# R^T over 125 partitions, with the bias term as its 126th row and without Q

### Which function is being tuned?

```
d_u = clip(1 + R.sum(axis=1), 1e-8) ** -0.5
d_i = clip(1 + R.sum(axis=0), 1e-8) ** -0.5
item_feats = item_features @ feat_w + feat_b
fu = d_u[:, None] * user_emb
fi = d_i[:, None] * item_feats
support_u = d_u[:, None] * (fu + R @ fi)
support_i = d_i[:, None] * (fi + R.T @ fu)
y = (support_u @ gcn_w + gcn_b) @ (support_i @ gcn_w + gcn_b).T
```

### Which lines change?

Q, bS and the row-wise copy of gb go away. The term gb * (rdeg * du) becomes one more row of the product with R^T in chunk 0: Z gets gb as its 126th row (through a 126th column of X before the transposes), and R^T gets rdeg * du, turned by TensorE, copied out by VectorE and placed in partition 125 by two small DMAs for pairs 0 to 5 and two for pairs 6 and 7, issued by ScalarE. The users' own term duEW is turned directly: pairs 0 to 3 ahead of aggregations 3 and 4, the others at the start of their propagation. R^T and the column sums go over 125 partitions, without the spreading and its matrix of places; XN is dropped, and X serves both uses.

```diff
             sp.dma_start(FT[:, :], item_feat_T).then_inc(s_feat, 16)
             for t in range(6, TILES):
                 load(t)
-            sp.dma_start(spread[:, :], item_places).then_inc(s_spread, 16)
             for j in range(PAIRS):
-                sp.dma_start(RT[:, j, :, :, :], ratings_T[j]).then_inc(s_RT[j], 16)
+                sp.dma_start(RT[0:IC, j, :, :, :], ratings_T[j]).then_inc(s_RT[j], 16)
 
             for j in range(PAIRS - 2):
                 for s in range(2):
...
                 nc.scalar.activation(scores_out(j, x, 0), PB[SLOTS[n % 3][0]][:, 0:HALF], ACT.Copy,
                                      scale=du[:, 2 * j:2 * j + 1]).then_inc(s_Y[0], 1)
 
+            def placed(n):
+
+                k, first = ROW_PAIRS[n], sum(ROW_PAIRS[:n])
+                act.wait_ge(s_rows, n + 1)
+                for s in range(2):
+                    nc.scalar.dma_start(RT[IC:IC + 1, first:first + k, 0, s, :],
+                                        rows[n][k * s:k * s + k, :]).then_inc(s_placed[n], 16)
+
+            placed(0)
             act.wait_ge(s_du, PAIRS)
             act.wait_ge(s_rsum, TILES)
             propagated(0)
             act.wait_ge(s_V3, 1)
             nc.scalar.activation(Vo[:, :], V3[:, :], ACT.Identity, bias=gb).then_inc(s_Vo, 1)
             propagated(1)
+            placed(1)
             evict(0, 0)
             evict(0, 1)
             propagated(2)
...
 
             def degrees_scaled(n):
 
-                tiles = slice(8 * n, 8 * n + 8)
-                pool.wait_ge(s_du, 4 * n + 4)
-                nc.gpsimd.tensor_tensor(sdeg[:, tiles], rdeg[:, tiles], du[:, tiles], ALU.mult).then_inc(s_sdeg, 1)
-
-            def biased(n, first, k):
-
-                tiles = slice(first, first + k)
-                nc.gpsimd.tensor_tensor(bS[:, tiles, :], gb_row.unsqueeze(1).to_broadcast([P, k, H]),
-                                        sdeg[:, tiles].unsqueeze(2).to_broadcast([P, k, H]),
-                                        ALU.mult).then_inc(s_bS, 1)
-                pool.wait_ge(s_bS, n + 1)
-                nc.gpsimd.tensor_tensor(Q[:, tiles, :], bS[:, tiles, :], duEW[:, tiles, :],
-                                        ALU.add).then_inc(s_Q, 1)
-
-            for j in range(4):
+                k, first = ROW_PAIRS[n], sum(ROW_PAIRS[:n])
+                tiles = slice(2 * first, 2 * first + 2 * k)
+                pool.wait_ge(s_du, first + k)
+                nc.gpsimd.tensor_tensor(sdeg[n][:, :, :], rdeg[:, tiles].rearrange("p (j s) -> p s j", s=2),
+                                        du[:, tiles].rearrange("p (j s) -> p s j", s=2), ALU.mult).then_inc(s_sdeg, 1)
+
+            for j in range(ROW_PAIRS[0]):
                 inverse_roots(j)
                 scaled(j)
             degrees_scaled(0)
-            for j in range(4, PAIRS - 1):
+            for j in range(ROW_PAIRS[0], PAIRS - 1):
                 inverse_roots(j)
                 scaled(j)
             inverse_roots(PAIRS - 1)
             pool.wait_ge(s_cdeg, 1)
             nc.gpsimd.tensor_tensor(di[:, :], cdeg[:, :], half_neg[:, 0:CH], ALU.pow).then_inc(s_di, 1)
-            pool.wait_ge(s_small, 16)
-            pool.wait_ge(s_sdeg, 1)
-            pool.wait_ge(s_duEW, PAIRS - 1)
-            biased(0, 0, 4)
-            biased(1, 4, 4)
             degrees_scaled(1)
-            pool.wait_ge(s_sdeg, 2)
-            pool.wait_ge(s_duEW_last, 1)
-            biased(2, 8, 8)
 
         @block.vector
         def _(dve):
...
                 dve.wait_ge(s_R[t], 16)
             nc.vector.reduce_sum(grown, R[:, FIRST:FIRST + 2, :].rearrange("p t (b i) -> p b i t", b=2),
                                  AX.X).then_inc(s_grown, 1)
+            dve.wait_ge(s_small, 16)
+            nc.vector.tensor_copy(X[:, :, IC], gb.to_broadcast([P, CH // 2])).then_inc(s_gb, 1)
             dve.wait_ge(s_fw_mm, 1)
             nc.vector.tensor_copy(FW[:, :], PB[B_X][:, 0:H + 1]).then_inc(s_fw, 1)
             added(4)
             added(5)
             dve.wait_ge(s_X_mm, 1)
             dve.wait_ge(s_fw, 1)
-            items = PB[B_X][:, 0:HALF]
-            nc.vector.tensor_scalar(XT[:, :].rearrange("p (c a r) -> p c a r", a=STRIPES, r=ONE),
-                                    bass.AP(items.tensor, items.offset,
-                                            [list(items.ap[0]), [IC, CH // 2], [STEP, STRIPES], [1, ONE]]),
+            nc.vector.tensor_scalar(X[:, :, 0:IC], PB[B_X][:, 0:HALF].rearrange("p (c i) -> p c i", i=IC),
                                     FW[:, H:H + 1], None, ALU.add).then_inc(s_X, 1)
             for t in range(6, LATE):
                 added(t)
 
+            def rows_out(n):
+                k = ROW_PAIRS[n]
+                dve.wait_ge(s_rows_mm, n + 1)
+                nc.vector.tensor_copy(rows[n][:, :], PB[B_X][0:2 * k, 0:P]).then_inc(s_rows, 1)
+
+            rows_out(0)
             dve.wait_ge(s_cs_mm, 1)
             nc.vector.transpose(csum[:, :, :].rearrange("p k q -> p (k q)"),
                                 PB[B_CS][:, 0:CH * ONE]).then_inc(s_csum, 1)
...
 
             dve.wait_ge(s_di, 1)
             dve.wait_ge(s_XT, 1)
-            nc.vector.tensor_tensor(Z[:, :, :].rearrange("p (b c) h -> p c b h", b=2),
-                                    PB[B_XT][:, 0:CH * H].rearrange("p (c b h) -> p c b h", b=2, h=H),
-                                    di[:, :].rearrange("p (b c) -> p c b", b=2).unsqueeze(3)
-                                    .to_broadcast([P, CH // 2, 2, H]), ALU.mult).then_inc(s_Z, 1)
+            nc.vector.tensor_tensor(Z[0:IC + 1, :, :].rearrange("p (b c) h -> p c b h", b=2),
+                                    PB[B_XT][0:IC + 1, 0:CH * H].rearrange("p (c b h) -> p c b h", b=2, h=H),
+                                    di[0:IC + 1, :].rearrange("p (b c) -> p c b", b=2).unsqueeze(3)
+                                    .to_broadcast([IC + 1, CH // 2, 2, H]), ALU.mult).then_inc(s_Z, 1)
             dve.wait_ge(s_DI, 1)
-            dve.wait_ge(s_XN, 1)
-            nc.vector.tensor_tensor(V1[:, :], PB[B_DI][:, 0:HALF], XN[:, :], ALU.mult).then_inc(s_V1, 1)
+            nc.vector.tensor_tensor(V1[:, :].rearrange("p (c i) -> p c i", i=IC),
+                                    PB[B_DI][:, 0:HALF].rearrange("p (c i) -> p c i", i=IC), X[:, :, 0:IC],
+                                    ALU.mult).then_inc(s_V1, 1)
             dve.wait_ge(s_V1, 1)
             dve.wait_ge(s_G, 1)
             nc.vector.tensor_tensor(V2[:, :], PB[B_G][:, 0:HALF], V1[:, :], ALU.add).then_inc(s_V2, 1)
...
 
             def features_by_item():
                 pe.wait_ge(s_X, 1)
+                pe.wait_ge(s_gb, 1)
                 for c in range(CH // 2):
-                    last = nc.tensor.transpose(PB[B_XT][:, c * P:(c + 1) * P], XT[:, c * P:(c + 1) * P], ident)
+                    last = nc.tensor.transpose(PB[B_XT][0:IC + 1, c * P:(c + 1) * P], X[:, c, :], ident)
                 last.then_inc(s_XT, 1)
 
             def item_scales():
                 pe.wait_ge(s_di, 1)
-                pe.wait_ge(s_spread, 16)
                 for c in range(CH // 2):
                     for b in range(2):
                         k = CH // 2 * b + c
                         last = nc.tensor.matmul(PB[B_DI][H * b:H * b + H, c * IC:(c + 1) * IC],
-                                                di[:, k:k + 1].to_broadcast([P, H]), spread[:, :],
+                                                di[0:IC, k:k + 1].to_broadcast([IC, H]), ident[0:IC, 0:IC],
                                                 start=True, stop=True, skip_group_check=True)
                 last.then_inc(s_DI, 1)
 
             def users_own(j):
 
-                pe.wait_ge(s_Q, 1 if j < 2 else 2 if j < 4 else 3)
-                last = nc.tensor.matmul(PB[B_U[group_of[j] % 2]][:, column_of(j):column_of(j) + P],
-                                 Q[:, 2 * j:2 * j + 2, :].rearrange("p s h -> p (s h)"), ident,
-                                 start=False, stop=True, is_transpose=True, skip_group_check=True)
-                return last
+                if j < PAIRS - 1:
+                    pe.wait_ge(s_duEW, j + 1)
+                else:
+                    pe.wait_ge(s_duEW_last, 1)
+                nc.tensor.matmul(PB[B_U[group_of[j] % 2]][:, column_of(j):column_of(j) + P],
+                                 duEW[:, 2 * j:2 * j + 2, :].rearrange("p s h -> p (s h)"), ident,
+                                 start=(j < 2), stop=False, is_transpose=True, skip_group_check=True)
+
+            def degrees_by_user(n):
+
+                pe.wait_ge(s_sdeg, n + 1)
+                if n > 0:
+                    pe.wait_ge(s_rows, n)
+                k = ROW_PAIRS[n]
+                nc.tensor.transpose(PB[B_X][0:2 * k, 0:P], sdeg[n][:, :, :].rearrange("p s j -> p (s j)"),
+                                    ident).then_inc(s_rows_mm, 1)
 
             def propagate(g):
                 pairs = GROUPS[g]
...
```

(76 more changed lines are left out.)

### What did one profiled run look like?

How to read it: one execution, slowest core, us unless ns; L and a number is a source line. 1 busy time by engine, 2 the same in 40 slices (tenths; PEclk the granted TensorE clock), 3 DMA queues, 4 the chain that set the end, 5 groups by cost and what they waited for, 6 DMA issues and landing times.

```text
span 55.8 us, 1014 instructions
## 1 busy us (share of the span) xinstructions
PE 46.9 (84%) x371; PEld 25.6 (46%) x371; DVE 26.5 (48%) x41; ACT 28.0 (50%) x57; POOL 17.4 (31%) x37
## 2 busy tenths in 40 slices
PE   3999796968949699999999999999999999993000
PEld 3224393532323233546896464646464865750000
DVE  0000048887999884234894800691049329058000
ACT  4419119684999999700051802691069249157000
POOL 2000602638087577699999200000000000000000
PEclk9999999999999999999999999999999999999995
DMA  0799999999999999999999999999961997897970
GB/s 0 157 387 340 372 368 402 405 411 402 409 392 409 405 395 431 435 401 423 423 423 423 423 425 422 407 397 435 422 275 47 404 409 288 322 366 310 374 286 6
DMA packets 6052, 19.84 MB, mean 356 GB/s; under 512 B 800, under 2 KB 1696, under 8 KB 6048
## 3 DMA queue, kind: packets, MB, share of 16 engines
q1 hardware_dynamic: 5904, 19.59, 89.3%
q10 hardware_dynamic: 144, 0.19, 0.9%
HBM read 13.64 MB, written 6.14 MB: 355 GB/s over the span
## 4 chain that ended last, share of the span: by engine, by line
PE 55%; DMA 16%; SPq 11%; DVE 3%; issue 3%; POOL 2%; ACT 0%; POOLq 0%
PE PB L447 20%; PE PB L466 18%; DMA R<-ratings 16%; PE PB L382 10%; SPq L130 7%; DVE Y L352 3%; PE PB L432 3%; PE PB L391 3%; POOL du L237 1%; SPq L141 1%; PE PB L424 1%; SPq L138 1%; SPq L135 1%; SPq L134 1%; POOL duEW L243 1%
## 5 line engine op out<-in xcount | busy, mean ns | idle before, releaser
L179 ACT ACTIVATE Y<-R 128x750 f32<-128x750 f32 x16 | 13.3, 829 | 6.2 <-DMA R<-ratings 5.8
L352 DVE TENSOR_SCALAR Y<-PB,du 128x375 f32<-128x375 f32 x16 | 9.7, 608 | 11.7 <-PE PB L466 11.5
L382 PE MATMUL PB<-R,duEW 128*64 128x375 f32 x64 | 11.6, 489 | 2.4 <-POOL duEW L243 2.4
L447 PE MATMUL PB<-RT,Z 128*64 128x128 f32 (+1 forms) x144 | 11.7, 312 | 0.0
L196 ACT ACTIVATE Y<-PB,du 128x375 f32<-128x375 f32 x16 | 9.2, 574 | 3.2 <-PE PB L466 2.6
L447 PEld LDWEIGHTS PB<-RT,Z 128*64 128x64 f32 x144 | 8.5, 137 | 3.7 <-issue 2.1
L190 ACT COPY U<-PB 128x128 f32<-128x128 f32 (+1 forms) x6 | 1.8, 302 | 13.2 <-PE PB L432 13.2
L292 DVE TENSOR_TENSOR PB<-PB,R 128x750 f32<-128x750 f32 x8 | 7.6, 945 | 0.6
L382 PEld LDWEIGHTS PB<-R,duEW 128*64 128x64 f32 x64 | 4.0, 135 | 8.0 <-POOL duEW L243 4.6
L466 PE MATMUL PB<-Vo,U 64*128 64x375 f32 x32 | 6.8, 501 | 0.0
L466 PE MATMUL PB<-Vs,U 64*128 64x375 f32 x32 | 6.5, 482 | 0.0
(11 more groups left out here) (42 smaller groups left out, 29.5 us busy)
## 6 DMA issues: line engine op xcount, KB each, us to landing
RT<-ratings_T SPq DMA_DIRECT2D x8, 768.0 KB, 17.2
R<-ratings SPq DMA_DIRECT2D x16, 375.0 KB, 8.3
scores<-Y SPq DMA_DIRECT2D x6, 750.0 KB, 4.5
scores<-Y SPq DMA_DIRECT2D x5, 187.5 KB, 3.2
FT<-item_feat_T SPq DMA_DIRECT2D x1, 375.0 KB, 7.4
scores<-Y SPq DMA_DIRECT2D x1, 375.0 KB, 2.7
WET<-weights_emb_T SPq DMA_DIRECT2D x1, 320.0 KB, 4.7
WET<-weights_emb_T SPq DMA_DIRECT2D x1, 256.0 KB, 5.0
```

The lines of the kernel that those rows point to most:

```text
L179: nc.scalar.activation(Y[:, t % 8 * ITEMS:(t % 8 + 1) * ITEMS], R[:, t, :], ACT.Identity, accum_out=rsum[:, t:t + 1]).then_inc(s_rsum, 1)
L352: nc.vector.tensor_scalar(scores_out(j, x, 1), PB[SLOTS[n % 3][1]][:, 0:HALF], du[:, 2 * j + 1:2 * j + 2], None, ALU.mult).then_inc(s_Y[1], 1)
L382: last = nc.tensor.matmul(PB[B_G][H * b:H * b + H, 0:HALF], duEW[:, t, :], R[:, t, b * HALF:(b + 1) * HALF], start=(t == 0), stop=(t == TI ...
L447: nc.tensor.matmul(bank[H * s:H * s + H, at:at + k * P], Z[:, c, :], RT[:, first:first + k, c, s, :], start=(g < 2 and c == 0), stop=False ...
```

### How long did it take before?

| | before |
|---|---|
| time, median of 2 runs | 58.26 us (58.18 to 58.35) |
| profiled execution: time, span | 57.97 us, 55.8 us |
| TensorE matmul busy | 46.9 us, 84% |
| TensorE weight loads | 25.6 us, 46% |
| ScalarE, VectorE, GpSimd busy | 28.0, 26.5, 17.4 us |
| bytes read and written in HBM | 13.64 MB, 6.14 MB |
| R^T transfers | 8 of 768 KB, median 17.2 us from issue to landing |

### What did the forecast say?

Five DMA engines were to bound the kernel: other loads to 19.6 us, R^T 46.8 us to 66.4, stores 15.4 us to 81.8, landing 0.3 and overhead 2.2 to 84.3; predicted 84.0 us, range 79 to 87 (8 in 10).

### What happened to the run time?

The edit cost 47.6% of the run time.

| | before | after |
|---|---|---|
| time, median | 58.13 us (57.94 to 58.40, 10 runs) | 85.83 us (85.61 to 88.53, 11 runs) |
| ratio after to before | | 1.476, 95% interval 1.473 to 1.480 |
| profiled execution: time, span | 57.97 us, 55.8 us | 86.15 us, 84.1 us |
| packets in the main queue | 5904 | 5648 |

The account below looks back on a forecast made before the run.

Parts of the forecast that it names:

- the step that carried the forecast: R^T loads: 125 rows run on five of 16 DMA engines, moving 131 GB/s in place of 412 to 426.
- The sum: One of the five engines: other loads to 19.6 us, R^T to 66.4, stores to 81.8, landing and overhead to 84.3.
- The small DMAs priced at nothing: Placing the bias row: only a propagation's last chunk wants it and the rows exist early, so no cost.
- The transposes priced at 0.9 us: Propagations: four of eight duEW transposes stay inside, so about 0.9 us of the Q transposes' 1.8 us goes.
- The strongest way to the other side: R^T loads shared over all 16 engines, TensorE bounds as before, 57.3 us; within 2% of before had 7%.

### Why was the prediction right, and where it missed?

**The main cause, and the step that carried the forecast.** The forecast was that R^T loads of 125 rows run on five of the 16 DMA engines, since 5 is the largest number up to 16 that divides 125, and that the kernel becomes bound by those five. It was right: the time went from 58.13 to 85.83 us. With 125 rows as the only change to the kernel before, the time was 86.44 us, beside 58.55 for that kernel on the same chip, with R^T at 133 GB/s, a DMA share of 0.32 and five completion packets per transfer. With the rest of the change but 128 rows it was 58.98 us. The Trainium skill, "DMA: Bandwidth & Descriptors", section "Why a DMA increments its semaphore by 16 and not by 1", states that rule of the largest divisor. The runs agree with it at 125 rows (5 engines), 126 (14), 120 (15) and 64 (16), by their packet counts.

**The sum.** It took one of the five engines and added its work: other loads to 19.6 us, R^T to 66.4, its sixteenth of the stores to 81.8, and 84.3 as the time. The packet records of the changed kernel have each term. R^T began at 20.5 us, 0.9 later: the other loads had been priced at 400 GB/s, but all traffic averaged 382 GB/s from 2 to 20 us. R^T took 47.2 us against 46.8. The stores behind it took 15.5 us, from 67.6 to 83.2, against 15.4. The last landing came 0.9 us behind the last packet, against 0.3, at 84.1 us. All four were small and to the same side, and so the forecast of 84.0 was low by 1.8 us, with the measured time inside its range of 79 to 87. The order of the work on the five engines, loads, then R^T, then their share of the stores, was as forecast.

**The small DMAs priced at nothing.** This step failed, though the result hides it. The change places the bias row with small DMAs, of which the first propagation's last chunk needs two. With R^T at full rate the second of these landed 4.72 us after its issue and held the first propagation 0.91 us; without TensorE's wait for them the ratio to the kernel before fell from 1.0105 to 0.9931, which is 1.0 us. With R^T cut into 120 and 5 rows they held it 2.98 us. In the changed kernel only 0.3 us of weight loading is put down to them. It had been argued that the rows exist early. They do, at 23.4 us, but a transfer of 3 KB beside a loaded queue on the same engines is priced by its landing and not by its size.

**The transposes priced at 0.9 us.** Of the eight transposes of the users' own term, four leave the propagations, and the prediction took 0.9 us off for them. Mis-sized: without the wait above, the rest of the change is worth 0.4 us (0.1 to 0.7). From the first propagation to the last score product the chain is 0.69 us shorter: 0.89 for the four, less 0.20 for a new transpose, that of rdeg * du for the last two pairs, which the change puts between propagations 0 and 1 and the prediction did not count. The other 0.3 us would have to be lost ahead of the first propagation, where the moved transposes now run; that was not separated, and it is within the interval.

**The strongest way to the other side.** It was that the rows are shared over all 16 engines after all, for 57.3 us. No run showed it. Even R^T at full rate would not have given that time, because of the wait for the small DMAs: 58.98 us.

### What carries over to other kernels?

Before trimming padding rows from a transfer, find the largest number up to 16 that divides the row count, and compare engine by engine: the busiest engine's bytes over all loads and stores set the end (here 47 us for R^T on five engines, where at 128 rows it hid behind TensorE). Then look at the DMA share and the GB/s together: a share below 1 with steady GB/s in proportion (0.32 and 133) says too few engines, a share near 1 with low GB/s (1.02 and 232) says engines that are busy but slow, here most likely because they hinder each other. A tiny transfer whose result a product waits for belongs in the sum with the time that it needs to land among the traffic of that moment (here 4.7 us for 3 KB), even when it has a queue to itself.

### What did the runs show of the hardware?

- **How a tile's rows are cut into transfers can slow every engine.** With 128 rows in one transfer a packet of 6144 bytes took 234 ns. Cutting the same rows into 0 to 63 and 64 to 127, on the same 16 engines, made it 435 ns and R^T 232 GB/s, and the kernel took 67.8 us in place of 58.2. 120 rows on 15 engines took 376 ns (66.5 us) and 126 rows on 14 took 327 ns (64.5 us). With 125 rows on five engines it was 234 ns again. The smaller size of a transfer does not do it: in the run with the halves (384 KB each) loads of 375 KB flowed at 392 to 408 GB/s. The Trainium skill, "SBUF — State Buffer", section "Door 1: The DMA port swizzle (why `[64,N]` ≈ `[32,N]`)", states that partitions are reached over 16 ports and that partitions 0 to 63 reach only eight of them. If ports set the rate, halves that go one after the other would run at half of it, by an estimate from that page, and the trace comes near: 232 against 426 GB/s, 0.54. That ports are what slowed the halves is so by exclusion, and that they also slowed 120 and 126 rows fits, but no run isolates it.
- **The issue queue stalls behind slow transfers.** Eight R^T issues occupied SyncE for 33.4 us in the changed kernel, 7.05 before. The first store, issued from the same engine, had its scores evicted by 38.4 us and was issued at 44.6.
- **Short rows move slower per engine.** In the tail of the changed kernel, with only stores left, a share of 0.30 moved 111 GB/s, 23 GB/s for each busy engine; with R^T a share of 0.32 moved 133, 26 for each. The packet records put it down mostly to the row size: in that tail a row of 6000 bytes took 238 ns (25 GB/s) and one of 1500 bytes 66 ns (23 GB/s), while R^T's rows of 6144 bytes took 234 ns (26 GB/s). It is not the direction, as loads with rows of 1288 bytes took 56 ns in the kernel before, also 23 GB/s.
- **The clock falls in the waits.** After 7.4 us without a matmul, the window from 44 to 50 us had a granted clock of 0.64 of 2.4 GHz, that is partly the level of 1.2 GHz, and 24 matmuls took 4.32 us where they took 2.81 before, at a granted clock of 1.00. It did not set the changed kernel's end: about five packets or more were in flight without a gap from 22 to 82 us, and the stores ran on for some 10 us after the last compute.
